# Which ACT step each of Pool's five scatters per pair of experts waits for

### What does this kernel compute?

```python
logits = x @ router_weight.T
probs = softmax(logits)
top_v, top_i = top_k(probs, 8)
comb = zeros((T, 64)).at[arange(T)[:, None], top_i].add(top_v)
def body(acc, (w_gu, w_d, c)):            # scanned over the 64 experts
    gate, up = split(x @ w_gu.T, 2, axis=-1)   # 256 -> 2 * 128
    y = silu(gate) * up @ w_d.T                # 128 -> 256
    return acc + c[:, None] * y
```

### Which lines change?

`hold` makes Pool wait for a semaphore to reach a value. Each of ACT's steps of an expert has a semaphore that counts experts (`silu_done`, `xt_high`, `h_high`, `w_high`); `y_weighted` counts the three output copies of an expert (NJ = 3). In `send`, e is the expert whose rows go out and j the chunk. A wait for `silu_done` at e+3 is for ACT's silu of expert e+2, and `more` leaves the wait out where that expert doesn't exist. `y_weighted` at e*NJ+NJ+1 is the first output copy of expert e+1.

```diff
                 for j in range(2):
                     hold(pool, POOL_H, y_weighted, e * NJ + (j + 1))
-                    if j and more(i, n + 4):
-                        hold(pool, POOL_H, xt_high, e + 5)
+                    if more(i, n + 2):
+                        hold(pool, POOL_H, h_high if j else silu_done, e + 3)
                     pool.indirect_dma_start(
                         y_rows, bass.IndirectOffsetOnAxis(ap=IDXE[:, n % YS, j:j + 1], axis=0),
                         Y[:, n % YS, j, :], None, bounds_check=TOK * K8 - 1, oob_is_err=False).then_inc(sent[n % YS], 16)
                 if n % 2:
                     hold(pool, POOL_H, y_weighted, e * NJ + NJ)
-                    if more(i, n + 4):
-                        hold(pool, POOL_H, w_high, e + 5)
+                    if more(i, n + 1):
+                        hold(pool, POOL_H, y_weighted, e * NJ + (NJ + 1))
```

### Where does the old version spend its time?

The page is one execution under the profiler, slowest core; times in us unless marked ns, Lnnn a source line. Parts: engine busy times, 40 slices in busy tenths (PEclk is TensorE's granted clock), DMA queues, the critical chain, the costliest instruction groups (busy, mean ns, idle before and its releaser), DMA issues.

```text
span 776.7 us, 13918 instructions
## 1 busy us (share of the span) xinstructions
PE 514.0 (66%) x4004; PEld 400.4 (52%) x4004; DVE 521.2 (67%) x1425; ACT 418.5 (54%) x869; POOL 380.0 (49%) x416
## 2 busy tenths in 40 slices
PE   0336884786688988888810398898999989890000
PEld 0233553554455655555410297887888888780000
DVE  4723662685588888777447177778778787770987
ACT  5124662665468677666600287777778777780000
POOL 8410221166255555544567136676777767673000
PEclk9999887997799899999955599999999999996555
DMA  5999898899777667792223558777787777725885
GB/s 111 232 247 201 219 246 197 226 280 244 169 181 178 176 178 164 167 269 90 69 99 115 157 176 270 234 260 252 250 265 253 253 241 258 262 82 194 307 318 195
DMA packets 68880, 160.87 MB, mean 207 GB/s; under 512 B 12441, under 2 KB 32943, under 8 KB 66784
## 3 DMA queue, kind: packets, MB, share of 16 engines
q1 hardware_dynamic: 47024, 98.75, 44.3%
q0 software_dynamic: 19632, 59.43, 26.0%
q10 hardware_dynamic: 2176, 2.10, 0.8%
HBM read 90.34 MB, written 74.07 MB: 212 GB/s over the span
## 4 chain that ended last, share of the span: by engine, by line
DMA 30%; PE 19%; DVE 18%; SPq 10%; issue 10%; POOL 6%; ACT 5%; POOLq 1%; ACTq 0%; DVEq 0%
DMA y_rows<-PE_T,IDX 16%; DVE MX L738 6%; SPq L429 5%; PE OX L1287 5%; POOL x_rows L628 5%; PE ST L1270 5%; DMA k_scr<-KS 4%; DMA ACC<-y_rows 4%; DVE OT L1039 4%; DMA KP<-k_scr 4%; PE SC L1422 3%; SPq L419 3%; ACT WP L1172 2%; PE SC L1252 2%; DVE PE_T L962 2%
## 5 line engine op out<-in xcount | busy, mean ns | idle before, releaser
L738 DVE TENSOR_REDUCE MX<-SC 128x4 f32<-128x1024 f32 x128 | 153.7, 1215 | 93.6 <-PE SC L1252 93.6
L1103 ACT ACTIVATE PE_T<-ST 128x512 f32<-128x512 f32 x256 | 139.1, 597 | 140.9 <-PE ST L1270 140.6
L674 POOL DMA_INDIRECT y_rows<-PE_T,IDXE x128 | 148.0, 1156 | 66.0 <-DVE IDXE L979 22.9
L628 POOL DMA_INDIRECT x_rows<-XN,IDX x128 | 125.1, 977 | 89.9 <-DVE IDX L795 35.2
L1252 PE MATMUL SC<-KP,QC 32*128 32x256 f32 x512 | 62.3, 348 | 101.6 <-issue 37.1
L1422 PE MATMUL SC<-XTP,WP 128*128 128x320 f32 x768 | 124.7, 312 | 0.0
L1270 PE MATMUL ST<-QC,KP 128*128 128x256 f32 x512 | 114.5, 344 | 6.8 <-ACT PE_T L1103 5.5
L1422 PEld LDWEIGHTS SC<-XTP,WP 128*128 128x128 f32 x768 | 114.7, 190 | 0.2 <-issue 0.2
L1270 PEld LDWEIGHTS ST<-QC,KP 128*128 128x128 f32 x512 | 81.0, 215 | 51.1 <-ACT PE_T L1103 26.7
L1252 PEld LDWEIGHTS SC<-KP,QC 32*128 32x128 f32 x512 | 41.9, 212 | 117.8 <-issue 83.2
L1287 PE MATMUL OX<-PE_T,V 128*32 128x256 f32 x1024 | 82.7, 449 | 0.0
(11 more groups left out here) (135 smaller groups left out, 775.2 us busy)
## 6 DMA issues: line engine op xcount, KB each, us to landing
W<-experts_dram SPq DMA_DIRECT2D x64, 384.0 KB, 4.5
x_rows<-FILL POOLq DMA_DIRECT2D x40, 576.0 KB, 9.1
XE<-x_rows SPq DMA_DIRECT2D x64, 288.0 KB, 4.8
ACC<-y_rows SPq DMA_DIRECT2D x16, 1024.0 KB, 7.5
QC<-q_scr SPq DMA_DIRECT2D x64, 128.0 KB, 6.8
X<-x_rows SPq DMA_DIRECT2D x32, 144.0 KB
k_scr<-KS SPq DMA_DIRECT2D x16, 256.0 KB, 5.9
q_scr<-QS SPq DMA_DIRECT2D x16, 256.0 KB, 4.1
```

The costliest lines, as they stand in the source:

```text
L628: pool.indirect_dma_start(x_rows, bass.IndirectOffsetOnAxis(ap=IDX[:, rows, k:k + 1], axis=0), XN2[:, rows, :], None).then_inc(dispatched[ ...
L674: pool.indirect_dma_start(y_rows, bass.IndirectOffsetOnAxis(ap=IDXE[:, n % YS, j:j + 1], axis=0), Y[:, n % YS, j, :], None, bounds_check=T ...
L738: nc.vector.tensor_reduce(MX[:, u // 4].rearrange("p r (j g) -> p j r g", j=2)[:, :, :, group(u) % 4], SC[:, u % 2, :, :].rearrange("p j ( ...
L1103: nc.scalar.activation(PE_T[:, h % EXP_RING, :], ST[:, j, :], ACT.Exp, scale=SCALE).then_inc(exp_done, 1)
```

### What were the times without the change?

| what | before |
|---|---|
| median of 3 runs | 777.58 us (774.18 to 778.97) |
| the profiled execution, its own time | 778.52 us |
| its span in the profile | 776.7 us |
| mean granted TensorE clock | 0.867 of full speed |
| busy: PE, DVE, ACT, POOL | 514.0, 521.2, 418.5, 380.0 us |
| the chain that ended last: DMA y_rows<-PE_T,IDX | 16% of the span |
| scatters L674 (two an expert) x128 | 148.0 us busy, 1156 ns mean |
| scatters L681 (one a pair) x32 | 31.9 us busy, 998 ns mean |

### What was predicted before the run?

The prediction took a once-per-pair ring through the fifth scatter's landing to bound the experts. A fifth scatter 1.32 us later over 27 pairs adds 35.6 us to 778 (813 us); less 4 us for a shorter landing, 809 us, range 790 to 822.

### What happened to the run time?

The edit cost 2.3% of the run time.

| what | before | after |
|---|---|---|
| median of 10 runs each | 775.87 us (771.29 to 779.62) | 793.98 us (790.23 to 796.63) |
| ratio, 95% interval | | 1.023 (1.020 to 1.026) |
| the profiled execution, its own time | 778.52 us | 794.38 us |
| its span | 776.7 us | 792.5 us |
| mean granted TensorE clock | 0.867 | 0.860 |

A forecast was written before the change was run, and what follows sets the result against it.

The forecast's parts named there:

- a ring once per pair: Among the experts: DVE's index copy waits for the landing of the pair's fifth scatter, 49.9 us in 27 waits.
- The first three scatters: In Pool's queue: their moved waits cost little, as they already start 0.30 us after one another.
- The collision: Fourth scatter starts at 517.66 inside DVE's weight subtraction, takes 1.73 us; fifth starts 1.32 us later, 35.6 us over 27 pairs.
- The step that failed: the landing: Fifth scatter's landing may get a little shorter, starting further behind its expert's two loads: 4 us taken off.
- The rival that the prediction named: Fifth scatter lands 1.4 us sooner, cancelling the delay: 775 us; chance 0.05 within 1%, 0.03 faster by over 1%.
- The low case: Fourth scatter escapes DVE's subtraction and takes 0.98 us; fifth starts 0.55 us late: 15 us, 793 us.

### Why the prediction had the direction and the place right, and one term wrong

The kernel became slower because the fourth of the five scatters of a pair now starts inside a DVE instruction that blocks it, and the fifth, whose landing DVE waits for once a pair, starts behind it. The fourth's new wait alone, put into the kernel before, gave 790.6 us against 777.0 us (ratio 1.022, 1.015 to 1.029), as much as the whole change (1.023); with only that wait put back the ratio was 1.008. Of the 1.30 us by which the fifth starts later behind ACT's split of the hidden rows, 0.55 us come from the fourth's later release and 0.75 us from the blocking: in two pairs whose fourth wasn't blocked the fifth started 3.28 us after the end of DVE's wait, where the median is 4.03 us, and 2.73 us in the kernel before.

- **What bounds the experts.** The prediction named a ring once per pair: the fifth scatter lands, DVE copies indices, DVE computes the hidden rows, ACT splits them, and the next fifth scatter starts. This held. With a ring of four index buffers instead of two, which takes DVE's wait away, the kernel took 764.5 us without the change and 764.6 us with it. DVE's wait for the landing grew from 52.3 us to 66.6 us with the change, 14.3 of the 14.5 us that the experts took longer.
- **The first three scatters.** The prediction said that they cost little. This held. With all waits moved but the fourth's, the kernel took 781.9 us, 5 us more than the kernel before, and the fifth scatter started 0.27 us later in a pair: it then waited for an output copy that ended later than the weight split did.
- **The collision.** The prediction placed the fourth scatter's start 0.06 us inside DVE's subtraction of the weights, from rows of the kernel before, and gave it 1.73 us. This held. Measured in one pair: start 514.40 in a subtraction that began at 514.33, 1.73 us long. It was stretched so in 24 of 32 pairs; in two others it started 0.03 us inside, took 0.98 us, and the subtraction took 1.02 us instead of 0.95. The fifth starts 2.89 us after the hidden split where it was 1.59 us: 1.30 us, against 1.32 us predicted. Over all pairs that wait, the stretch ahead of the fifth grew by 1.20 us, from 2.80 to 4.00 us. The Trainium skill says in "SBUF — State Buffer", section "Who interferes with whom", that a DVE instruction with two SBUF inputs contends with a GpSimd instruction that reads SBUF; a scatter's indices lie there. The trace of the kernel after agrees: of 55 scatters that started inside the weight subtraction (both inputs in SBUF) 53 took more than 1.05 us and, by the median, ended 0.85 us after it did, while none of 32 that started inside the subtraction of the rows alone (one input in PSUM) took more than 1.05 us.
- **The step that failed: the landing.** The prediction let the time from the fifth scatter's start to its landing get "a little shorter" and took 4 us off for it. Up to DVE's index copy it fell from 5.24 to 4.56 us a pair, 0.68 us, which over 27 pairs is 18 us. With that the sum is 27 x (1.20 - 0.68) = 14 us, against the 14.5 us that the traces differ by among the experts, and not the 31 us behind the forecast of 809 us. The rival that the prediction named, a landing 1.4 us sooner, came true by half. The term was an estimate from no row: the landing was read in one pair only, with the scatter at its old place, and treated as almost fixed. The trace of the kernel before had one pair with a stretched fourth scatter, whose fifth started 4.04 us after the end of DVE's wait and took 4.54 us to the index copy; at its 4.54 us in place of 5.24 us the term would have come out at 19 us. Moving the loads of that expert from 0.96 us ahead of the scatter to 0.42 us behind it left the landing short (4.28 us) and the time at 795.0 us, so their order against the scatter isn't the cause. Once SyncE loads nothing more, the landing takes 2.1 to 2.7 us, which points to the loads as what makes it long; which of them give the 0.68 us stays open.
- **The low case.** The prediction gave 793 us for a fourth scatter that escapes the subtraction. The time came out at 794 us, but not in that way: the scatter didn't escape, and that the two numbers meet is luck. The 0.55 us that the prediction gave the fifth for this case did show in the two pairs whose fourth wasn't blocked (3.28 against 2.73 us). When the fourth was released ahead of the weight subtraction instead, it ran into the one of the hidden rows (1.20 us long), the fifth started only 0.27 us later than before, and the kernel took 785.5 us (ratio 1.016, 1.011 to 1.020).

### What carries over to other kernels?

When waits are spread so that no queue is crowded, look first for the transfer whose landing another engine waits for: the queue's idle time just ahead of it (here 1.2 us in Pool) is slack that it needs, and a neighbour that is moved into it delays it. Place the start of an indirect scatter against the spans of DVE instructions with two SBUF inputs, as a start 0.07 us inside one of 0.95 us made the scatter 0.75 us longer. Before a duration is taken as fixed at a new place, look in the trace for an occurrence that already stands there. Doubling a small index buffer (here 4 bytes a partition each) that closes a ring can matter more than the order of the issues: it gave 8 us here, and the kernel was then the same with either order.

### What did the runs show of the hardware?

- Pool's scatter of 0.98 us stretches to 1.73 us when it starts 0.07 us inside a 0.95 us DVE subtraction with both inputs in SBUF, to 1.20 us 0.14 us inside one of 0.48 us, and not at all inside one of 0.95 us that has one input in PSUM. Where it is stretched, it ends 0.85 us after DVE's instruction. A start 0.03 us inside wasn't stretched. In the traces of all nine kernels, every scatter of output rows that took over 1.05 us started inside a DVE subtraction with both inputs in SBUF.
- A scatter that starts 1.20 us later in the pair lands 0.68 us sooner after its start (5.24 to 4.56 us), and the order against the nearest loads doesn't explain it. Behind the last loads of the kernel after it takes 2.1 to 2.7 us.
- Pool starts a scatter 0.85 us after the end of the ACT instruction that it waits for (513.55 to 514.40), but 0.30 us after its own previous one.
